# First steps of a stage queued behind the last steps of the stage before, at two of three stage boundaries

### What does this kernel compute?

```python
# first block: retention (4 heads), then attention + 8 dense experts
h = layernorm(x) * (1 + ca) + sa
x = x + ga * retention(h)               # q, k rotated; decay mask; norm; gate; @ Wo
h = layernorm(x) * (1 + cb) + sb
y = h + attention(h)                    # one head of 128
gates = softmax(y @ Wg + bg)            # 8 experts, all of them used
e = relu(einsum('bsh,ehd->bsed', y, W1) + b1)          # 128 -> 512
x = x + gb * (y + einsum('bse,bseh->bsh', gates, einsum('bsed,edh->bseh', e, W2) + b2))
# second block: two transformer layers, then attention + routed experts
h = layernorm(x) * (1 + ca) + sa
for l in range(2):
    h = h + attention2(ln(h)); h = h + gelu_like(ln(h) @ w1 + b1) @ w2
x = x + ga * h
h = layernorm(x) * (1 + cb) + sb
h = h + attention4(rmsnorm(h) * g1)
n = rmsnorm(h) * g2
x = x + gb * (h + shared(n) + top2_of_8_experts(n))
```

### What does the change do?

The step loops of A and C take a second step function and run it behind their own late steps; what is left of B and D follows in `rest()`. A's steps 17 to 21 carry B's steps 0 to 4; C's steps 33 to 38 carry D's steps -4 to 1. The boundary from B to C stays as it was.

```diff
-def pipeline(eng, lag, step, lead=0):
+def pipeline(eng, lag, step, lead=0, next_from=None, next_step=None):
     for i in range(-lead, B + lag):
         step(Step(i))
+        if next_from is not None and i >= next_from:
+            next_step(i - next_from)
...
+def pipeline_of_two_layers(lag, step, lead, next_from, next_step):
     for i in range(-lead, 2 * B + lag):
         step(Step(i, layers=2))
+        if i >= next_from[0]:
+            next_step(i - next_from[0] + next_from[1])
...
+        B_FROM = B + 1
+        B_FIRST = B + LAG_A - B_FROM
+        D_FROM = (2 * B + 1, -4)
+        D_FIRST = 2 * B + LAG_C - D_FROM[0] + D_FROM[1]
```

On every engine but SyncE (here TensorE) the order becomes:

```diff
-            pe_a(pe)
-            before_b(pe)
-            pe_b(pe)
+            b_step, b_rest = pe_b(pe)
+            pe_a(pe, b_step)
+            b_rest()
             before_c(pe)
-            pe_c(pe)
-            before_d(pe)
-            pe_d(pe)
+            pe.wait_ge(in_d, 32)
+            pe.wait_ge(prep_d, 2)
+            d_step, d_rest = pe_d(pe)
+            pe_c(pe, d_step)
+            d_rest()
```

The rounding of the experts' weights moves. All 16 ScalarE copies go into A's steps 6 to 13, two at the end of each; the 16 VectorE subtractions go into B's steps 0 to 3, two at slot 5 and two at slot 14:

```diff
@@ act_a, at the end of step(s)
+                if s.i in SPLIT_STEPS:            # range(6, 14)
+                    act.wait_ge(in_b, 32)
+                    for j in (s.i - SPLIT_STEPS[0]) * 2, (s.i - SPLIT_STEPS[0]) * 2 + 1:
+                        half_, hi = (0, w1_hi) if j < SPLIT_BLOCKS else (NW, w2_hi)
+                        k = j % SPLIT_BLOCKS * DF0
+                        nc.scalar.activation(hi[:, k:k + DF0], pw[:, half_ + k:half_ + k + DF0], ACT.Copy)\
+                            .then_inc(split_hi, 1)
@@ dve_b
-                if i == 1:
-                    split_dve(dve, pw[:, NW:2 * NW], w2_hi, w2_lo, NW, SPLIT_BLOCKS, SPLIT_BLOCKS)
...
+                    if i < 4 and k in (5, 14):
+                        rounded_rest(dve, 4 * i + (0 if k == 5 else 2))
...
+        def rounded_rest(dve, first):
+            for j in (first, first + 1):
...
+                if j == 2 * SPLIT_BLOCKS - 1:
+                    dve.wait_ge(SA["wo"], SA.n("wo", B))
+                dve.wait_ge(split_hi, 2 * SPLIT_BLOCKS)
+                nc.vector.tensor_tensor(out=lo[:, k:k + DF0], in0=pw[:, half_ + k:half_ + k + DF0],
+                                        in1=hi[:, k:k + DF0].bitcast(fp32), op=ALU.subtract).then_inc(split_done, 1)
```

In place of the barriers stand single waits, on the first use of each shared buffer or bank and on each sample of X, for instance:

```diff
+                        if a == 0:
+                            pe.wait_ge(SA["m"], SA.n("m", B * H0))
...
+                        dve.wait_ge(SA["x"], SA.n("x", n + 1))
                         norm_stats(dve, LB, 0, n, n % 2, X)
...
+                        if m == 0 and c == 0:
+                            pe.wait_ge(SA["x"], SA.n("x", B))
                             pe.wait_ge(split_done, SPLIT_BLOCKS)
...
+                if b == 0:
+                    pe.wait_ge(S["hid"], S.n("hid", 4 * B))
+                    pe.wait_ge(L2["h"], L2.n("h", 2 * B))
```

More of the change, by code:

```diff
@@ L355, in build, with pe_a @@
         rr = w_b[:, 16:32].rearrange("p (a n) -> p a n", a=2)
-        rrw = w_b[:, 512:1024]
+        rrw = w_b[:, 1024:1536]
         score_banks = [banks[k] for k in (1, 2, 4, 5)]
         LAG_A = 6
-        def pe_a(pe):
+        B_FROM = B + 1
+        SPLIT_STEPS = range(6, 14)
+        def pe_a(pe, b_step):
             def scores(b, p):
@@ L460, in step, with act_a @@
                     ins.then_inc(SA["wo"], 1)
-            pipeline(pe, LAG_A, step)
-        def act_a(act):
+            pipeline(pe, LAG_A, step, 0, B_FROM, b_step)
+        def act_a(act, b_step):
             def step(s):
@@ L502, in step @@
                                          scale=modT[:, 1, at(b)], bias=modT[:, 0, at(b)]).then_inc(SA["hi"], 1)
-            pipeline(act, LAG_A, step)
+                if s.i in SPLIT_STEPS:
[5 more added lines that the diff above has]
+                            .then_inc(split_hi, 1)
+            pipeline(act, LAG_A, step, 0, B_FROM, b_step)
         def modulation_rows(dve):
@@ L603, in step @@
                     modulation_rows(dve)
-            pipeline(dve, LAG_A, step)
+            pipeline(dve, LAG_A, step, 0, B_FROM, b_step)
         def gated(dve, S, ready, b, p, half, bank):
@@ L638, in step @@
                     norm_rstd(pool, LA, 0, s.b(0), s.p(0))
-            pipeline(pool, LAG_A, step)
+            pipeline(pool, LAG_A, step, 0, B_FROM, b_step)
         def sp_a(sp):
@@ L673, in build @@
         W2_BEHIND, GATED_BEHIND = 3, 4
-        h_banks = [banks[k] for k in (1, 4, 5)]
+        B_FIRST = B + LAG_A - B_FROM
+        h_banks = [banks[k] for k in (3, 4, 5)]
         SB = signals("qk_mm qk v_mm v s_mm mx ex:2 rc p:2 pt_mm pt av at wo xp xh xl lg_mm lg:3 ex2 gt:3 "
-                     "gT_mm gT")
+                     "gT_mm gT", "b_")
         SBP = signals("h:32 r:32 lo:32 w2:32 gd:8 s:8 fs y x", "pair_", batches=PAIRS)
@@ L768, in step @@
                             pe.wait_ge(SB["lg"], SB.n("lg", o * 3 + 1))
+                        if n == 0:
+                            pe.wait_ge(SA["sg"], SA.n("sg", B))
                         norm_transpose(pe, LB, 0, n, n % 2, banks[0])
@@ L784, in step @@
                         pe.wait_ge(SBP["lo"], SBP.n("lo", m * CHUNKS + c + 1))
-                        if c == 0:
+                        if m == 0 and c == 0:
                             pe.wait_ge(split_done, 2 * SPLIT_BLOCKS)
@@ L791, in step, with rest @@
                                 c % CH == 0, c % CH == CH - 1).then_inc(SBP["w2"], 1)
-            for i in range(B + LAG_B):
-                step(i)
+            def rest():
+                for i in range(B_FIRST, B + LAG_B):
+                    step(i)
+            return step, rest
         def act_b(act):
@@ L824, in step @@
                         act.wait_ge(SB["av"], SB.n("av", a))
-                        nc.scalar.activation(PT_b, banks[3][:, :].rearrange("p (c n) -> p c n", c=NT), ACT.Copy)\
+                        if a == 0:
+                            act.wait_ge(SA["sg"], SA.n("sg", B))
+                        nc.scalar.activation(PT_b, banks[1][:, :].rearrange("p (c n) -> p c n", c=NT), ACT.Copy)\
                             .then_inc(SB["pt"], 1)
@@ L843, in step @@
                         act.wait_ge(SB["xp"], SB.n("xp", n - 1))
+                        if n == 0:
+                            act.wait_ge(SA["lo"], SA.n("lo", B))
                         nc.scalar.activation(hT[:, n % 2, :], banks[0][:, 0:T], ACT.Identity,
@@ L855, in step, with rest @@
                             .then_inc(SBP["r"], 1)
-            for i in range(B + LAG_B):
-                step(i)
+            def rest():
+                for i in range(B_FIRST, B + LAG_B):
+                    step(i)
+            return step, rest
+        W2_ORDER = (0, 1, 3, 4, 5, 6, 7, 2)
+        def rounded_rest(dve, first):
+            for j in (first, first + 1):
+                if j < SPLIT_BLOCKS:
+                    half_, hi, lo, k = 0, w1_hi, w1_lo, j * DF0
+                else:
+                    half_, hi, lo, k = NW, w2_hi, w2_lo, W2_ORDER[j - SPLIT_BLOCKS] * DF0
+                if j == 2 * SPLIT_BLOCKS - 1:
[3 more added lines that the diff above has]
+                                        in1=hi[:, k:k + DF0].bitcast(fp32), op=ALU.subtract).then_inc(split_done, 1)
         def dve_b(dve):
@@ L861, in step @@
                 n, a, o = sample(i), sample(i - 1), sample(i - 2)
-                if i == 1:
-                    split_dve(dve, pw[:, NW:2 * NW], w2_hi, w2_lo, NW, SPLIT_BLOCKS, SPLIT_BLOCKS)
+                if i == 0:
+                    dve.wait_ge(in_b, 32)
+                    nc.vector.tensor_scalar(bq_scaled, col(PACK_B, pb, "bq"), SCALE_B, None, ALU.mult)\
+                        .then_inc(prep_b, 1)
                 for k in range(SLOTS_S):
@@ L872, in step @@
                         dve.wait_ge(SB["av"], SB.n("av", a))
+                        if a == 0:
+                            dve.wait_ge(SA["av"], SA.n("av", B * H0))
                         nc.vector.tensor_copy(vt[:, 0, :, 0:128], banks[2][:, 0:T].rearrange("p (t n) -> p t n", t=NT))\
@@ L1055, in first_layer, with pe_c @@
             return Step(s.i, s.j, s.u)
-        def pe_c(pe):
+        def pe_c(pe, d_step):
             def step(s):
@@ L1149, in step, with act_c @@
                     norm_transpose(pe, L, 0, s.b(1), s.p(1), banks[0])
-            pipeline_of_two_layers(pe, LAG_C, step, lead=2)
-        def act_c(act):
+            pipeline_of_two_layers(LAG_C, step, 2, D_FROM, d_step)
+        def act_c(act, d_step):
             def step(s):
@@ L1218, in step, with dve_c @@
                                          bias=col(PACK_C, pk, "b1")).then_inc(L["h"], 1)
-            pipeline_of_two_layers(act, LAG_C, step, lead=2)
-        def dve_c(dve):
+            pipeline_of_two_layers(LAG_C, step, 2, D_FROM, d_step)
+        def dve_c(dve, d_step):
             def step(s):
@@ L1305, in step @@
                     modulate_dve(dve, SCZ, LCX, first_layer(s))
```

(113 more changed lines are left out.)

42 lines of the change are left out of this document (22 added, 20 removed).

### What did one profiled run look like?

One profiled execution on the slowest core, in us unless ns is written; L12 is line 12 of the kernel. 1 busy time (PEld: TensorE's weight loads), 2 busy tenths in 40 slices (PEclk: granted clock), 3 DMA queues, 4 the chain that ended last, 5 costly groups with the idle time before them and its releaser, 6 DMA issues.

```text
span 1337.2 us, 25349 instructions
## 1 busy us (share of the span) xinstructions
PE 1199.7 (90%) x7728; PEld 985.6 (74%) x7728; DVE 999.7 (75%) x2940; ACT 944.3 (71%) x2309; POOL 502.0 (38%) x669
## 2 busy tenths in 40 slices
PE   4999848999999999999588999999948999899997
PEld 2899736888888888888457778888745666778886
DVE  4788744777767767677589999999867887677675
ACT  1454344888888888888458788888836898566665
POOL 1355412232323323233544432222246661245555
PEclk7899955999999999999789999999988999999999
DMA  7000020211211212122100000000000000000000
GB/s 289 4 10 9 12 117 9 44 41 45 44 41 43 40 38 50 36 51 51 36 18 13 13 9 2 3 8 9 9 21 21 17 18 2 0 13 14 24 18 27
DMA packets 42614, 42.45 MB, mean 32 GB/s; under 512 B 4320, under 2 KB 41440, under 8 KB 42096
## 3 DMA queue, kind: packets, MB, share of 16 engines
q1 hardware_dynamic: 42480, 40.82, 11.4%
HBM read 38.48 MB, written 2.33 MB: 31 GB/s over the span
## 4 chain that ended last, share of the span: by engine, by line
PE 71%; DVE 13%; issue 7%; ACT 6%; POOL 2%; DMA 1%; POOLq 0%; DVEq 0%; ACTq 0%
PE bank L256 14%; PE bank L257 13%; PE bank L258 13%; PE bank L1133 4%; PE bank L1502 4%; PE bank L328 2%; PE bank L1066 2%; DVE w_d L1629 2%; PE bank L1078 2%; PE bank L1089 2%; PE bank L1143 1%; DVE xn L320 1%; DVE st L283 1%; PE bank L763 1%; PE bank L716 1%
## 5 line engine op out<-in xcount | busy, mean ns | idle before, releaser
L943 DVE TENSOR_TENSOR lo_b<-w_ab,hi_b 128x512 fp32r<-128x512 f32 x256 | 203.5, 797 | 119.6 <-ACT hi_b L854 117.9
L853 ACT ACTIVATE w_ab<-bank,pb 128x512 f32<-128x512 f32 x256 | 176.7, 690 | 48.6 <-PE bank L258 31.7
L963 POOL TENSOR_TENSOR summed_b<-summed_b,w_b 128x512 f32<-128x512 f32 x56 | 97.3, 1738 | 217.6 <-DVE w_b L936 217.6
L854 ACT ACTIVATE hi_b<-bank,pb 128x512 fp32r<-128x512 f32 x256 | 175.2, 685 | 0.0
L304 POOL TENSOR_TENSOR ve<-mv,epsilons 128x2 f32<-128x2 f32 x128 | 29.3, 229 | 302.5 <-DVE mv L287 302.3
L256 PE MATMUL bank<-xp_hi,w_hi 128*128 128x512 f32 x256 | 117.7, 460 | 0.0
L1840 POOL TENSOR_TENSOR w_a<-w_a 128x512 f32<-128x512 f32 x64 | 83.1, 1298 | 86.9 <-ACT w_a L1591 86.5
L256 PE MATMUL bank<-hi_b,w_hi 128*128 128x512 f32 x256 | 101.7, 397 | 0.0
L257 PE MATMUL bank<-xp_lo,w_hi 128*128 128x512 f32 x256 | 101.7, 397 | 0.0
L258 PE MATMUL bank<-xp_hi,w_lo 128*128 128x512 f32 x256 | 101.3, 396 | 0.0
L257 PE MATMUL bank<-lo_b,w_hi 128*128 128x512 f32 x256 | 100.8, 394 | 0.0
(11 more groups left out here) (254 smaller groups left out, 3561.9 us busy)
## 6 DMA issues: line engine op xcount, KB each, us to landing
G_b<-gates SPq DMA_DIRECT2D x128, 128.0 KB, 4.0
pw<-in_pw SPq DMA_DIRECT2D x1, 4096.0 KB, 14.1
gate<-modrow SPq DMA_DIRECT2D x64, 64.0 KB, 2.9
modb<-modrow SPq DMA_DIRECT2D x32, 128.0 KB, 2.9
X<-in_x SPq DMA_DIRECT2D x4, 512.0 KB, 10.9
out<-X SPq DMA_DIRECT2D x8, 256.0 KB, 2.8
pd<-in_pd SPq DMA_DIRECT2D x1, 1993.0 KB, 10.1
pa<-in_pa SPq DMA_DIRECT2D x1, 1921.5 KB, 10.4
```

What stands on the lines that cost most here:

```text
L853: nc.scalar.activation(r_b[:, g % 3, :], h_banks[g % 3][:, :], ACT.Relu, bias=bias)
L854: nc.scalar.activation(hi_b[:, c % 4, :], h_banks[g % 3][:, :], ACT.Relu, bias=bias)\
L943: nc.vector.tensor_tensor(out=lo_b[:, c % 4, :], in0=r_b[:, (m * CHUNKS + c) % 3, :], in1=hi_b[:, c % 4, :].bitcast(fp32), op=ALU.subtract)\
L963: nc.gpsimd.tensor_tensor(out=summed_b[m % 2], in0=src, in1=gated_b[:, e % 2, :], op=ALU.add).then_inc(SBP["s"], 1)
```

### How fast was the old version?

| what | before |
|---|---|
| median of 3 runs | 1338.5 us (1338.06 to 1339.58) |
| profiled execution | 1338.95 us |
| its span | 1337.2 us |
| TensorE matmul (PE) busy | 1199.7 us, 90% |
| TensorE weight load (PEld) busy | 985.6 us, 74% |
| VectorE (DVE) busy | 999.7 us, 75% |
| ScalarE (ACT) busy | 944.3 us, 71% |
| GpSimd (POOL) busy | 502.0 us, 38% |
| chain that ended last | PE 71%, DVE 13%, issue 7%, ACT 6% |
| mean granted TensorE clock | 0.944 of full speed |

### What happened to the run time?

Run time stayed within half a per cent, up by 0.29%.

The changed kernel takes 1342.37 us (median of 13 runs, 1338.57 to 1346.68) against 1338.73 us for the kernel before, timed beside it (13 runs, 1334.09 to 1340.33). The ratio is 1.0029, 95% interval 1.0016 to 1.0041: a little slower, by more than the measurement is uncertain. "Attention step" here means, as in the prediction, a step of stage A, the retention; "the experts" are stage B, "the layers" C, "the last stage" D.

A forecast was written before the change was run, and what follows sets the result against it. The prediction took the kernel, where the change acts, to be bound by a drain and a refill, not engine throughput. Gains of 18 and 11 us at the two boundaries less 2 for roundings made 27: 1311 us, range 1297 to 1323.

The forecast's parts named there:

- The sixteen ScalarE roundings: Roundings moved into attention steps, where ScalarE is under half busy; charged 2 us.
- The strongest way to the other side: Copies and fill's waits stall TensorE, 3 us in each of eight attention steps, ending near 1350; slower given 0.03.
- Fill step 0 of the experts: First boundary: falls beside a nearly full attention step and mostly disappears, one of four fill steps of 12.3 us.
- Fill steps 1 to 3: First boundary: follow drain steps on in-order queues, end to end; 16.4 plus three times 12.3 us is 53.
- a clock that would stay up longer: First boundary: a little taken off the sum because TensorE's clock may stay up longer, leaving about 53 us.
- The first merge: First boundary, attention to experts: about 53 us against 71.2, a gain of 18.
- the last stage's lead steps: Second boundary: VectorE's norms and roundings fill idle time of the drain; 6 of 17 us charged, 11 gained.

### Why was the prediction wrong?

The forecast was 1311 us (range 1297 to 1323) and a gain of 27; the kernel ends at 1342.37 against 1338.73, a loss of 3.6. The main cause is the new place of the sixteen ScalarE copies that round the experts' weights: queued at the end of eight steady attention steps (steps of stage A, the retention) they stand on the loop that sets the step's time, and those eight steps take 82.3 us instead of 65.0. The same copies five instructions earlier in the same steps make the changed kernel 1321.46 us instead of 1342.37, and put alone into the kernel before, at the changed kernel's place, they make it 1351.37 instead of 1340.04.

- The sixteen ScalarE roundings were to cost 2 us, because that engine is under half busy in the attention. This step failed, and it turned the sign. They cost 17.3 us: eight steps lost 1.04 each to the copies themselves and six of them another 1.5, because TensorE, idle for 1.1 us in each step, was granted half its clock for part of it. The busy share was no measure of it. In the trace of before, ScalarE's last rounding of a step, its copy and its square follow each other without a gap (74.79, 75.35 and 75.87 us), and TensorE's variance product starts at 76.55, as soon as they are done. That queue position had no slack; 5 us earlier in the same queue, ahead of the values' copy at 70.34, ScalarE idled 1.97 us in each step.
- The strongest way to the other side was named rightly: copies that stall TensorE in each of eight steady steps. It was priced at 3 us a step and about 1350; it came at 2.2 a step. It was given a chance of 0.03, though the chain of waits of the kernel before already showed a position without a gap.
- Fill step 0 of the experts was to fall beside a nearly full attention step and mostly disappear, which saved one of four fill steps of 12.3 us. This failed too. In the kernel before, step 0 took only 4.2 us (steps 1 to 3 took 13 to 15 each), so there was far less to save. And it did not disappear: on TensorE its transpose stands ahead of the last attention scores and waits for VectorE, GpSimd and VectorE again; TensorE did 0.34 us of work in the five from 173 to 178, the scores start 13.5 us into step 17 instead of 8.2, and the step went from 6.9 to 14.1 us.
- Fill steps 1 to 3 were to follow the drain steps end to end, which made 53 us from the last attention scores to the row that the prediction took for the first expert product (it is the second). This held in the main: 57.0 us were measured, 70.7 before. Each drain step waits for a fill step and the fill for the drain, and attention steps 17 and 18 took 14.1 and 19.8 us. The sum was 2 us too low by its own terms: 16.4, three times 12.3 and 2 are 55.3, and the rest was taken off for a clock that would stay up longer, but it stood at 0.50 from 200 to 220 us as before. The Trainium skill, "Perfetto Trace Analysis", "Tensor Engine Instruction (MATMUL, LD_WEIGHTS)", says that ScalarE, VectorE and GpSimd take their instructions strictly in the order given. The trace agrees: in the changed kernel ScalarE's copy of a step's output starts at 88.84 us, behind the two weight copies, though the last products of that output had ended by 86.5. TensorE's matmuls kept their order too: the attention's last scores, queued behind a transpose that waited for VectorE, start at 178.5 with it.
- The first merge, then, was to gain 18 us. In the changed kernel's trace 8.4 were won up to the second expert product (13.7 by the shorter way from the last scores, less 5.3 by which these came later) and 7.2 to the end of that stage. With this merge taken out of the kernel whose copies stand earlier, the time rises by 9.7 us, of which its trace shows 5.7 between step 17 and the first expert product; the rest lies where the instructions are the same.
- At the second boundary the last stage's lead steps were to fill VectorE's idle time in the drain: 6 of 17 us charged, 11 gained. The gain was mis-sized: 1.0 us in the traces, 2.0 in the medians when the second merge is taken out alone, with intervals that overlap. The lead steps did leave the end of the boundary (12.5 us less), but the drain grew by 11.6: the first of its last four products on TensorE comes 18.4 us after the last scores instead of 13.5, and the four start 22.3 us apart instead of 15.7, three of them at the low clock (3.3 to 3.6 us for sixteen matmuls that take 2.0 at full clock).
- Open: with the copies placed well the kernel is 18.6 us faster than the one before, and the two merges, taken out one at a time, are 11.7 of that. The other 7 are not explained. That the rounding has left the boundary is the obvious reason, and the traces give it little: with the copies alone moved, the way from step 17 to the first expert product shortened by 1.1 us, and with copies and subtractions moved and no first merge by 0.8, though 5.4 us of subtractions and 4.0 of copies had stood on the chain there. Another 1.7 came behind the first product, where TensorE had waited 1.72 us for one VectorE instruction.
- Left out: the loads of later weights, which start when the rounding ends, now collide with the experts' first gates. A store of 8 KB takes 9.0 us (1.8 in the median further on) and TensorE idles about 1.7 us. This was read from the trace alone.

The two merges, then, gave 11.7 us at most where 29 were predicted for the two boundaries, and a cost of 17.3 us, charged at 2, outweighed all that was won.

### What carries over to other kernels?

Before work is moved into a "half idle" engine, look at the chain of waits in a steady step and find the position in that engine's queue at which it waits; a position that the chain passes without a gap has no slack, however small the busy share. Merging drain and fill step by step on in-order queues makes each wait for the other's hand-overs: where both are bound by hand-overs the step times nearly add, and one waiting transpose ahead of ready work held the last scores back by 5.3 us here. And a short idle in a loop in which TensorE was full can cost more than its length: 1.04 us of copies cost 2.2 a step.

### What did the runs show of the hardware?

That one idle of about 1.1 us in each attention step takes the granted clock down was not expected: the stretch from 60 to 140 us stands at 0.87 with TensorE busy 72.3 of 80 us, and at 1.00 with 79.3. More than half of what the copies cost (9.0 of 17.3 us) came that way. It does not come in every step: with the copies alone in the kernel before, the same idle was there in all eight steps, the first two ran at full clock, and four of the eight had the low level in them.

The clock's history also moves single executions: in the kernel before attention steps 4 and 5 last 9.6 us each, in the profiled execution with the copies earlier in their steps 8.1, with the same instructions there. The merged second boundary took 48.3, 46.8 and 44.5 us in three profiled executions with the same instructions there. So a difference of up to 4 us between two profiled executions can't be put down to a change.
